# Two late query units moved behind the values, in float32, with reordered stores and loads

### What is the reference?

```python
mod = (_silu(c) @ wmod).reshape(1, 6, 1, -1)        # sa, ca, ga, sb, cb, gb
h = _layernorm(x) * (1 + ca) + sa
# bitnet_linear: y = (h @ sign(w).T) * (mean|w| * scale), then nan_to_num
q, k, v = bitnet_linear(h, wq), bitnet_linear(h, wk), bitnet_linear(h, wv)   # 32 heads, 8 key heads of 16
attn = softmax(q @ k.T / 4)
x = x + ga * bitnet_linear(attn @ v, wo)
h = _layernorm(x) * (1 + cb) + sb
x = x + gb * (moe(h) + shared(h))
```

### Which lines change?

Late units 0 and 1 (WHOLE = 2) come directly behind the values, multiplied in float32 from hT, each followed by one share of the maxima; the row stretch takes the next six shares, and four late units follow. ScalarE reads the two units out ahead of the rows, and GpSimd makes the remainder h_lo only after them. SP issues the store of the first query unit ahead of the key loads, and the load of its half ahead of the second store. VectorE copies the modulation columns after 30 slots of the 46. The scores' second pair of banks waits for the late readout, where the whole attention stage did. Expert weights are loaded two experts at a time inside the loop over groups, where four were loaded ahead of it, six one by one in it, and two behind it.

```diff
--- before.py
+++ after.py
@@ -27,6 +27,7 @@
 V_UNITS = 2
 LATE_UNITS = 2 * QK_TILES - EARLY
 ALL_UNITS = EARLY + V_UNITS + LATE_UNITS
+WHOLE = 2
 PIECES = 6 + LATE_UNITS
 FLT_MAX = 3.4028234663852886e38
 LN_EPS = 1e-5
@@ -340,16 +341,17 @@
 
             store_parts(0)
             store_parts(1)
-            sp.wait_ge(k_ones, 1)
             for b in range(2):
                 sp.wait_ge(parts_out[b], 32)
+            store_parts(2)
+            sp.wait_ge(k_ones, 1)
             load_k(0, 0)
-            store_parts(2)
+            sp.wait_ge(cols_mm, 3)
+            sp.wait_ge(parts_out[0], 64)
+            load_q(0, 0, 0)
             store_parts(3)
-            sp.wait_ge(cols_mm, 3)
-            for half in range(2):
-                sp.wait_ge(parts_out[half], 64)
-                load_q(0, 0, half)
+            sp.wait_ge(parts_out[1], 64)
+            load_q(0, 0, 1)
             load_k(1, 1)
             for half in range(2):
                 load_q(1, 1, half)
@@ -492,7 +494,7 @@
                         pool.dma_start(q_parts_d[2 * (u // 2 + 1) + b, part, :, :, cols].rearrange("d h n -> (d h) n"),
                                        src[r]).then_inc(late_out[u], 16)
 
-            pool.wait_ge(v_ready, 2)
+            pool.wait_ge(qkv_mm, EARLY + V_UNITS + WHOLE)
             for n in range(2 * KC):
                 half, k = divmod(n, KC)
                 cols = slice(half * HALF, (half + 1) * HALF)
@@ -505,6 +507,7 @@
                     .then_inc(vg_ready, 1)
 
             split_late(0)
+            pool.wait_ge(v_ready, 2)
             copy_v(0, 0)
             split_late(1)
             copy_v(1, 1)
@@ -554,8 +557,6 @@
                                c_bc[:].rearrange("p k n -> p (k n)").unsqueeze(1).to_broadcast([P, count, D]))\
                     .then_inc(zero_out, 16)
 
-            load_experts(0, 2)
-            load_experts(2, 2)
             per = TILES // (KC - 1)
             zero_rows(per * (KC - 1), TILES - per * (KC - 1))
             with pool.Fori(0, KC - 1) as i:
@@ -565,8 +566,7 @@
 
                     pool.wait_ge(pv_done, i * 32 + (par + 1) * 16)
                     pool.wait_ge(oT_ready, i * 4 + (2 * par + 2))
-                    group_v(i * 2 + (par + 2), par, i * 2 + (par + 4), 1)
-            pool.dma_start(wgu_sb[:, NKV + 2:LATE, :], wgu[:, NKV + 2:LATE, :]).then_inc(wgu_in, 16)
+                    group_v(i * 2 + (par + 2), par, i * 4 + 2 * par, 2)
             pool.dma_start(sgu_sb[:], sgu).then_inc(sgu_in, 16)
             divide(NKV - 2, 0)
             pool.wait_ge(oT_ready, 2 * NKV - 2)
@@ -662,6 +662,15 @@
             act.wait_ge(abs_ready, 2)
             nc.scalar.activation(signw_o, signw_o, ACT.Sign).then_inc(sign_ready, 1)
 
+            def read_late(u):
+
+                n = EARLY + V_UNITS + u
+                act.wait_ge(qkv_mm, n + 1)
+                nc.scalar.activation(late[:, u, :], ps[:, 2 + n % 2, :], ACT.Copy,
+                                     scale=scol[:, 2 + u // 2:3 + u // 2]).then_inc(late_read, 1)
+
+            for u in range(WHOLE):
+                read_late(u)
             copy_row(2, ps[:, 4, :])
             act.wait_ge(w_sums, 1)
             nc.scalar.activation(o_mean, ps[:, 0, :], ACT.Copy, scale=1.0 / D).then_inc(o_scaled, 1)
@@ -674,12 +683,8 @@
             copy_row(6, ps[:, 4, :])
             act.wait_ge(mod_mm, 2)
             nc.scalar.activation(rows[:, 1, :], ps[:, 0, :], ACT.Copy).then_inc(mod_read, 1)
-            for u in range(LATE_UNITS):
-                n = EARLY + V_UNITS + u
-                act.wait_ge(qkv_mm, n + 1)
-                nc.scalar.activation(late[:, u, :], ps[:, 2 + n % 2, :], ACT.Copy,
-                                     scale=scol[:, 2 + u // 2:3 + u // 2]).then_inc(late_read, 1)
-
+            for u in range(WHOLE, LATE_UNITS):
+                read_late(u)
 
             def read_o(g, half):
                 act.wait_ge(pv_done, g * 16 + 8 * half + 8)
@@ -934,9 +939,10 @@
                 split_unit(n)
             for half in range(V_UNITS):
                 scale_v(half)
-            period(0, first=True, divisors=(), wait_sent=False, stop=LEAD)
+            middle = LEAD * (WHOLE + 6) // PIECES
+            period(0, first=True, divisors=(), wait_sent=False, stop=middle)
             mod_columns()
-            period(0, first=True, divisors=(), wait_sent=False, start=LEAD)
+            period(0, first=True, divisors=(), wait_sent=False, start=middle)
             period(1, divisors=(0,), wait_sent=False)
             with dve.Fori(2, NKV) as g:
                 period(g)
@@ -1204,13 +1210,17 @@
 
                 m, half = divmod(u, 2)
                 n = EARLY + V_UNITS + u
-                pe.wait_ge(lo_ready, KC * (half + 1))
+                if u >= WHOLE:
+                    pe.wait_ge(lo_ready, KC * (half + 1))
                 if u < 2:
                     pe.wait_ge(v_ready, u + 1)
                 else:
                     pe.wait_ge(late_read, u - 1)
                 w, cols = (m + 1) * P, slice(half * HALF, (half + 1) * HALF)
                 for k in range(KC):
+                    if u < WHOLE:
+                        last = mm(ps[:, 2 + n % 2, :], sign_r[:, k, w:w + P].bitcast(f32), hT[:, k, cols], k, KC)
+                        continue
                     for i, h in enumerate((h_hi, h_lo)):
                         last = mm(ps[:, 2 + n % 2, :], sign_r[:, k, w:w + P], h[:, k, cols], 2 * k + i, 2 * KC)
                 last.then_inc(qkv_mm, 1)
@@ -1287,6 +1297,8 @@
                     pe.wait_ge(max_row_in[half], g * 16 * PAIR + 16 * PAIR)
                 if not (first and s == 0):
                     pe.wait_ge(probs_ready, g * 32 + (2 * s + i - 1))
+                elif i == 1:
+                    pe.wait_ge(late_read, LATE_UNITS)
                 for j in range(PAIR):
                     rows_ = slice(j * STRIP, j * STRIP + AROWS)
                     last = T.matmul(ps[:, 2 * i + j, :], k_ring[rows_, par, kt * P:(kt + 1) * P],
@@ -1344,27 +1356,29 @@
                 start = LEAD * n // PIECES
                 max_slots(0, 0, start, LEAD * (n + 1) // PIECES - start, first=True)
 
+            for u in range(WHOLE):
+                late_unit(u)
+                share(u)
             rows_of(2)
-            share(0)
+            share(2)
             spread_row(2, w_sums)
             rows_of(3)
-            share(1)
+            share(3)
             spread_row(3, mod_mm)
             rows_of(4)
-            share(2)
+            share(4)
             mod_columns(4, ps[:, 1, 0:KC])
             rows_of(5)
-            share(3)
+            share(5)
             mod_columns(5, ps[:, 1, KC:2 * KC])
             rows_of(6)
-            share(4)
+            share(6)
             spread_row(6, mod_mm)
-            share(5)
-            for u in range(LATE_UNITS):
+            share(7)
+            for u in range(WHOLE, LATE_UNITS):
                 late_unit(u)
                 share(6 + u)
 
-            pe.wait_ge(late_read, LATE_UNITS)
             pe.wait_ge(o_scaled, 1)
             pe.wait_ge(mod_read, 2)
             pe.wait_ge(mcol_ready, 1)
@@ -1476,7 +1490,7 @@
                          start=True, stop=True).then_inc(dn_mm, 1)
 
             pe.wait_ge(tile_ready, 1)
-            pe.wait_ge(wgu_in, 16 * (NKV + 2))
+            pe.wait_ge(wgu_in, 16 * (NKV - 1))
             pe.wait_ge(wd_in, 16)
             transpose_x(0, 0, first=True)
             transpose_x(1, 1, first=True)
```

### What did one profiled run look like?

One profiled execution on the slowest core, in us unless ns is written; L12 is line 12 of the kernel. 1 busy time (PEld: TensorE's weight loads), 2 busy tenths in 40 slices (PEclk: granted clock), 3 DMA queues, 4 the chain that ended last, 5 costly groups with the idle time before them and its releaser, 6 DMA issues.

```text
span 750.1 us, 11230 instructions
## 1 busy us (share of the span) xinstructions
PE 667.7 (89%) x3197; PEld 314.6 (42%) x3198; DVE 494.9 (66%) x982; ACT 357.7 (48%) x451; POOL 197.2 (26%) x203
## 2 busy tenths in 40 slices
PE   3879989999799999999999998985999999999992
PEld 2453543333233333333333332333754466666540
DVE  6684666899788999999999992179150344444254
ACT  2541134677567767777767778413410123333211
POOL 3013499999001001010000100065016000000073
PEclk9996775999989999999999999997789999999996
DMA  8761021333623511253115510151205144545263
GB/s 319 292 182 53 0 58 30 99 95 98 256 71 107 176 34 54 70 177 108 39 60 170 218 37 24 36 232 56 113 28 196 57 127 151 136 160 147 91 199 137
DMA packets 38187, 88.03 MB, mean 117 GB/s; under 512 B 9680, under 2 KB 10320, under 8 KB 36496
## 3 DMA queue, kind: packets, MB, share of 16 engines
q1 hardware_dynamic: 26352, 49.40, 21.1%
q0 software_dynamic: 7344, 30.15, 11.8%
q10 hardware_dynamic: 4464, 8.13, 2.9%
HBM read 55.28 MB, written 32.11 MB: 117 GB/s over the span
## 4 chain that ended last, share of the span: by engine, by line
PE 61%; DVE 18%; DMA 8%; issue 6%; POOL 3%; ACT 2%; SPq 1%; POOLq 0%; DVEq 0%; ACTq 0%
PE ps L1131 20%; PE ps L1306 15%; PE ps L1267 15%; DVE mxh L892 12%; PE ps L1475 3%; PE ps L1292 2%; DMA sgu_sb<-in_wqkv 2%; PE ps L1449 2%; POOL wgu_sb L605 2%; DMA rt<-o_d 2%; DMA o_d<-r 1%; PE ps L1137 1%; PE ps L1469 1%; ACT rx L698 1%; DVE tmp L975 1%
## 5 line engine op out<-in xcount | busy, mean ns | idle before, releaser
L892 DVE TENSOR_REDUCE mxh<-ps 128x1 f32<-128x512 f32 x512 | 319.8, 683 | 61.1 <-PE ps L1267 55.0
L698 ACT ACTIVATE rx<-ps 128x1024 f32<-128x1024 f32 x256 | 250.6, 1022 | 112.0 <-PE ps L1292 111.5
L1267 PE MATMUL ps<-k_ring,q_ring 48*128 48x512 f32 x512 | 198.2, 480 | 24.7 <-DVE mxh L892 13.3
L1267 PEld LDWEIGHTS ps<-k_ring,q_ring 48*128 48x128 f32 x512 | 86.5, 196 | 203.5 <-DVE mxh L892 169.3
L1292 PE MATMUL ps<-q_ring,k_ring 50*128 50x512 f32 x512 | 156.2, 451 | 3.2 <-DVE mcol L877 1.8
L1306 PE MATMUL ps<-rx,r 128*32 128x512 f32 x1024 | 143.3, 633 | 0.7 <-ACT rx L698 0.7
L549 POOL TENSOR_TENSOR r<-r (+1 forms) x16 | 20.4, 1273 | 275.7 <-DMA r<-inv_d 275.5
L1292 PEld LDWEIGHTS ps<-q_ring,k_ring 50*128 50x128 f32 x512 | 74.2, 194 | 18.6 <-ACT rx L698 11.6
L1074 DVE TENSOR_SCALAR r<-ps,mcol 128x128 f32<-128x128 f32 x124 | 42.3, 404 | 31.3 <-PE ps L1449 31.3
L1131 PE MATMUL ps<-r,sgu_sb 128*128 128x512 f32 x128 | 59.3, 624 | 2.0 <-ACT r L725 2.0
L1131 PE MATMUL ps<-wgu_sb,r 128*128 x248 | 59.1, 381 | 1.4 <-issue 1.4
(11 more groups left out here) (187 smaller groups left out, 589.7 us busy)
## 6 DMA issues: line engine op xcount, KB each, us to landing
r<-rows_d SPq DMA_DIRECT2D x31, 256.0 KB, 2.8
moe_d<-r ACTq DMA_DIRECT2D x31, 256.0 KB, 2.2
rows_d<-c_bc POOLq DMA_DIRECT2D x3, 2560.0 KB, 11.5
wgu_sb<-in_wmod SPq DMA_DIRECT2D x1, 4096.0 KB, 26.4
q_ring<-q_parts_d SPq DMA_DIRECT2D x32, 128.0 KB, 2.7
o_d<-r SPq DMA_DIRECT2D x16, 256.0 KB, 2.1
r<-in_wd SPq DMA_DIRECT2D x1, 4096.0 KB, 13.9
k_ring<-k_parts_d SPq DMA_DIRECT2D x48, 64.0 KB, 2.5
```

The source lines that it names most:

```text
L698: nc.scalar.activation(probs[:, (2 * s + i) % 4, :], ps[:, 2 * i:2 * i + 2, :].rearrange("p b n -> p (b n)"), ACT.Exp, scale=DH ** -0.5).t ...
L892: V.reduce_max(mxh[:, half, at:at + 1], bank, AX).then_inc(max_read, 1)
L1267: T.matmul(bank, q_ring[rows_, par, half, i, t * P:(t + 1) * P], k_ring[rows_, par, kh * HALF:(kh + 1) * HALF], start=True, stop=True)\
```

### How fast was the old version?

| | us |
|---|---|
| median of three runs (748.53 to 751.53) | 749.72 |
| the profiled execution | 751.67 |
| its span | 750.1 |
| PE busy | 667.7 |
| DVE busy | 494.9 |
| ACT busy | 357.7 |
| POOL busy | 197.2 |

### What was predicted before the run?

Bound taken: a chain of TensorE's ordered stream before attention, VectorE's maxima and ScalarE's row copies. Units 2.9 us plus columns 1 to 2.5 made about 4.5, clock perhaps 1 more: 744.5 us, range 737 to 751.

### Did it help?

The edit saved 1.3% of the run time.

| | before | changed |
|---|---|---|
| median, us | 749.12 (741.97 to 751.53, 4 runs) | 738.74 (737.29 to 740.18, 4 runs) |
| ratio, 95% interval | | 0.9866 [0.9821, 0.9910] |
| profiled span, us | 750.1 | 738.0 |

The change takes 10.4 us off the median; 5.2 us were forecast.

The account below looks back on a forecast made before the run.

Parts of the forecast that it names:

- The units in the wait: Ahead of attention: two float32 units cost 6.9 us, about 4.8 filling TensorE's wait; 7.5 us go later, netting 2.9 us.
- The columns: At the start of attention: reading the modulation columns mid-stretch, not behind 46 maxima, should give 1 to 2.5 us more.
- the half-clock stretch in the first attention group stays: TensorE from 107 to 134 us: assumed to remain at half clock, so no gain counted there.
- The loads: Earlier query loads and spread expert loads: only keep waits away, counted as nothing.
- The clock when the wait is filled: Row stretch ahead of attention: filling TensorE's wait may keep part at full clock, perhaps 1 us more on average.
- A shift is not given back: Everything after the start of attention shifts with it; nothing found in the trace would give a shift back.

### Why the prediction had the direction and half the size

The kernel got faster by 10.4 us (749.12 to 738.74 us, ratio 0.9866 [0.9821, 0.9910]); forecast were 744.5 us, a gain of about 5 us, within 737 to 751. **The main cause is the reordered TensorE stream ahead of attention with its earlier column copy: with the expert loads left as they were and everything else of the change made, the kernel took 741.07 us against 750.26 (0.9900 [0.9869, 0.9932]), about three quarters of the gain by the ratios.** The forecast had that stream start attention earlier, and it did; that the first attention group would also run faster, it had not. The rest, which the forecast put at nothing, is the spreading of the expert loads: alone it gave 0.9951 [0.9914, 0.9989] (747.92 us against 750.26). In one profile of each kernel the gain is 3.2 us from the earlier start, 3.3 from the first attention group and 4.1 from the second, so the direction was right for the reason given, and the rest of the size came from two effects that were not in the sum. Half clock below is a granted clock of 0.50, and a step the distance from one value product of TensorE to the next.

**The units in the wait.** The forecast let two float32 units fill a wait of 4.8 us, the first of them from about 50 us, and set 6.9 us of work against 7.5 us that leave the later stretch. They ran for 3.67 and 3.70 us from 51.01 us, after a wait of 0.91 us for the values, and attention started at 101.58 us instead of 104.78. That is 3.2 us earlier, though the values ended 1.1 us later in that execution; from the end of the values it is 4.3, of about 4.5 forecast for the units and the columns together. The late units started 4.7 us later (79.89 to 84.61 us; 4.6 forecast). Four of them with their maxima took 6.0 us less than six had, where 7.5 were forecast, as the maxima behind the first of them still ran at half clock. This step held within the scatter: with the same stream and the expert loads as before, one profile starts attention at 98.88 us. With no float32 units and all else changed the median was 742.85 us, 4.1 us above the full change.

**The columns.** The forecast gave 1 to 2.5 us for reading the modulation columns mid-stretch, the wait itself, and assumed that the half-clock stretch in the first attention group stays. The wait was worth 1.76 us; the assumption failed. In all eight profiled kernels the clock falls to half within 5 us of the first score. The four that start it with this wait (1.76 to 1.92 us) then stay at half clock for 27 to 31 us and run six steps of the first group at 3.9 to 4.8 us instead of 2.7, and the group takes 53.8 to 54.3 us; in the four without it that stretch lasts 3 to 7 us and the group takes 47.5 to 50.7. Moving the column copy alone turns 54.0 into 48.3; putting it back in the changed kernel turns 50.7 into 53.8. What this is worth in the whole time is less sure. Putting it back cost 1.9 us by the medians, inside the scatter; moving it alone gave a ratio of 0.9922 [0.9855, 0.9988], but medians of 747.88 us against 748.75. Half-clock steps also come and go later.

**The loads.** The forecast said that the earlier query loads and spread expert loads keep only waits away and are worth nothing. This step failed: one of these waits was on the path. An 8 KB load of softmax sums took 9.29 us to land behind 5.25 MB that GpSimd had issued in 7 us; VectorE waited 3.54 us for it, TensorE 2.84, then came half-clock steps. With the loads alone spread, VectorE no longer waited, and the second group fell from 51.6 to 45.7 us. With all but the loads changed, the second group still took 51.5 us: there the row of maxima landed late, after 8.52 us. The late load of the kernel before was in the trace ahead of the prediction, 90 us behind the stretch that it studied. The Trainium skill (DMA: Bandwidth & Descriptors, section Issuing engines are not separate DMA queues) states that transfers started by different engines run on the same 16 DMA engines and interleave. The trace agrees: the late load was issued by SyncE, the bulk by GpSimd.

**The clock when the wait is filled.** The forecast gave about 1 us for keeping part of the row stretch at full clock. In the changed kernel the first half-clock stretch there, from 52.8 to 59.6 us before, is gone; a second one of 17 us stays (66.4 to 83.4 us before, 71.8 to 89.0 after). Five matmuls whose products are not used, put into the same wait of the kernel before, did as much to the clock (0.54 to 1.00 from 55 to 60 us) and started attention 1.8 us sooner; no change of the time could be told (0.9995 [0.9960, 1.0030]).

**A shift is not given back.** Each later group took 45.6 to 46.0 us in both kernels, so the last value product stands 10.4 us earlier (476.5 to 466.1).

What stays open: how the stream's share divides between the float32 units and the columns. Leaving out the float32 units cost about 4 us by the medians and copying the columns late about 2; the intervals overlap. Why a wait of 1.8 us goes with some 30 us at half clock is not shown either.

### What carries over to other kernels?

When a change also moves bulk loads, look through the whole chain of waits for small transfers that land late, not only at the stretch where the arithmetic changes: here 8 KB that landed late behind 5.25 MB cost one attention group 6 us. A wait of TensorE can be worth more than its own length, through the steps that run at half clock behind it: here a wait of 1.8 us went with 3 to 6 us in the group that followed, of which the whole time showed less. Filling the wait with work that nobody needs gave no gain that could be told; moving two units from the path into it gave about 4 us by the medians.

### What did the hardware show that was not expected?

TensorE's clock came in two levels, 0.50 and 1.00 of full speed (1.2 and 2.4 GHz), in every stretch without a change. Unbroken work did not bring it back at once: in the kernel before TensorE shows 27.00 us of busy time from 107 to 134 us, all at 0.50. The Trainium skill (TensorE: Matmul & The Clock Gate, section Part 1: The HAM clock gate) says that the default state is throttled and activity releases the throttle; the trace agrees on the two levels, but these 27 us, busy by the profile throughout, went unreleased, so busy time in this profile was no sign that the clock was about to rise. The short wait that went with this long stretch stood at the end of work at nearly full clock (0.97 from 84 to 105 us, 16.90 us busy of 21.00), not behind a long idle time.

The stretch behind the last value product, which no kernel here changes except in when its weights arrive, took from 270.8 to 276.4 us in the eight profiles (span less the last value product). Differences of 2 us between two kernels can therefore not be read from one profile each.
